# A gated linear recurrence on one core: projections, convolution and GELU of the next sequence inside the body of the present one

## The reference, cut to the stage that is changed

`x` is the normalized input of the stage (4 x 2 = 8 sequences of 256 tokens, 256 channels); HID is 320, KERNEL is 4.

## Time and profile before

| what | value |
|---|---|
| median of 3 runs | 7177.83 us (7176.45 to 7178.78) |
| the profiled execution's own time | 7175.3 us |
| its span in the trace | 7173.5 us |
| share of the span: TensorE / VectorE / ScalarE / GpSimd busy | 83% / 43% / 40% / 31% |
| first and last start of the output product (L344) | 1500.3 us and 1815.6 us |

### The profile page before, as it was taken

One profiled execution on the slowest core, in us unless ns is written; L12 is line 12 of the kernel. 1 busy time (PEld: TensorE's weight loads), 2 busy tenths in 40 slices (PEclk: granted clock), 3 DMA queues, 4 the chain that ended last, 5 costly groups with the idle time before them and its releaser, 6 DMA issues. The chain is left out here.

```text
span 7173.5 us, 125898 instructions
## 1 busy us (share of the span) xinstructions
PE 5933.8 (83%) x52932; PEld 3888.6 (54%) x52932; DVE 3095.2 (43%) x4518; ACT 2846.2 (40%) x5150; POOL 2242.8 (31%) x1577
## 2 busy tenths in 40 slices
PE   6777688955698868888888888888889998888999
PEld 5666466634466535555555555555644445665444
DVE  4333423232432335565555656555632115564211
ACT  2222334343343435455455454554531116674111
POOL 3333200000100025566655656555522220001222
PEclk8777788877788879889898889988889998889999
DMA  0000000000000000000000000000021110002111
GB/s 25 2 2 2 29 0 0 0 13 0 29 0 0 2 20 15 20 17 15 15 15 15 22 15 15 15 15 22 15 74 42 41 36 10 0 0 75 42 42 46
DMA packets 60565, 136.47 MB, mean 19 GB/s; under 512 B 11638, under 2 KB 24054, under 8 KB 58842
## 3 DMA queue, kind: packets, MB, share of 16 engines
q1 hardware_dynamic: 60122, 129.79, 5.4%
HBM read 127.26 MB, written 2.50 MB: 18 GB/s over the span
## 5 line engine op out<-in xcount | busy, mean ns | idle before, releaser
L569 PE MATMUL ps<-moe_xn_all,moe_w 128*128 128x512 f32 x1792 | 810.3, 595 | 0.0
L1399 PE MATMUL ps<-kda_xn_all,kda_w_front 128*128 128x512 f32 x808 | 464.4, 728 | 130.0 <-ACT kda_cv L1438 103.6
L569 PEld LDWEIGHTS ps<-moe_xn_all,moe_w 128*128 128x128 f32 x1792 | 341.2, 191 | 424.0 <-issue 423.3
L1688 POOL TENSOR_TENSOR kda_g<-kda_g,kda_f 128x512 f32<-128x512 f32 x225 | 422.9, 1879 | 458.1 <-DVE kda_rows L1680 451.4
L682 DVE TENSOR_TENSOR moe_h<-moe_silu,ps 128x512 f32<-128x512 f32 x224 | 154.0, 687 | 936.0 <-ACT moe_silu L624 928.6
L1511 DVE SCALAR_TENSOR_TENSOR kda_cv<-kda_pre,kda_w_front,kda_cv 128x1024 f32<-128x1024 f32 x297 | 542.2, 1826 | 3.6
L624 ACT ACTIVATE moe_silu<-ps 128x512 f32<-128x512 f32 x224 | 133.7, 597 | 986.5 <-PE ps L569 986.4
L525 POOL TENSOR_TENSOR moe_h<-moe_h,moe_cb 128x512 f32<-128x512 f32 x176 | 233.7, 1328 | 696.4 <-DVE moe_h L682 696.4
L579 PE MATMUL ps<-moe_h,moe_w 128*128 128x512 f32 x896 | 420.4, 592 | 0.0
L1680 POOL TENSOR_TENSOR kda_rows<-kda_q,kda_f 128x512 f32<-128x512 f32 x225 | 322.4, 1433 | 243.3 <-remote 215.2
L1399 PEld LDWEIGHTS ps<-kda_xn_all,kda_w_front 128*128 128x128 f32 x808 | 178.9, 233 | 346.4 <-issue 200.4
(11 more groups left out here) (504 smaller groups left out, 12830.9 us busy)
## 6 DMA issues: line engine op xcount, KB each, us to landing
kda_col<-kda_beta SPq DMA_DIRECT2D x34, 512.0 KB, 4.2
moe_w<-in_Mw SPq DMA_DIRECT2D x6, 2816.0 KB, 19.8
moe_cb<-kda_beta SPq DMA_DIRECT2D x64, 256.0 KB, 3.1
kda_w_front<-in_Kw SPq DMA_DIRECT2D x34, 455.0 KB, 4.9
moe_cb<-kda_beta SPq DMA_DIRECT2D x32, 224.0 KB, 2.9
kda_w_out<-in_Kw SPq DMA_DIRECT2D x32, 192.5 KB, 4.8
moe_cb<-kda_beta SPq DMA_DIRECT2D x32, 192.0 KB, 2.8
moe_cb<-kda_beta SPq DMA_DIRECT2D x32, 160.0 KB, 2.7
```

Source lines behind the costliest of these rows:

```text
L569: last = nc.tensor.matmul(ps_gu[u % 2][r], w13[:, k, i, r], n.xn[:, k, cols(c)], start=k == 0, stop=k == KD - 1)
L1399: last = nc.tensor.matmul(psum(g, FRONT + hf, BANK), w[:, at:at + P], xn_all[:, k, bass.ds(quad * QUAD + hf * BANK, BANK)], start=k == 0, ...
L1688: step(nc.gpsimd.tensor_tensor(halves(decay_g[:], h, 0), halves(decay_g[:], h, 0), second_total, ALU.mult))
```

```diff
+        xn_all = s.sb("xn_all", [P, KD, TOKENS + SEQ])
+        n = ln_setup(s, xn=xn_all)
...
+                step(nc.vector.memset(xn_all[:, :, TOKENS:], 0.0))
...
+        def project(ps, w, cols, done):
+            for t in range(HT):
+                for k in range(KD):
+                    last = nc.tensor.matmul(ps[:, t], w[:, k, t * P:(t + 1) * P], xn_all[:, k, cols], start=k == 0,
+                                            stop=k == KD - 1)
+            last.then_inc(done, 1)
+
+        def conv_in(act, ps):
+            act.wait_ge(m.rin_ready, 1)
+            for t in range(HT):
+                last = nc.scalar.activation(rbuf[:, t, CONV - 1:], ps[:, t], ACT.Identity, bias=vec[:, 1, t:t + 1])
+            last.then_inc(m.rin_in_sb, 1)
+
+        def gelu(act):
+            act.wait_ge(m.left_ready, 1)
+            for t in range(HT):
+                last = nc.scalar.activation(left[:, t], ps_left[:, t], ACT.Gelu_apprx_tanh, bias=vec[:, 0, t:t + 1])
+            last.then_inc(m.left_in_sb, 1)
+            act.wait_ge(m.left_in_sb, 1)
+
+        def conv(dve, step, t):
+            dve.wait_ge(m.rin_in_sb, 1)
+            step(nc.vector.tensor_scalar(u[:, t], rbuf[:, t, 0:SEQ], vec[:, 6, t:t + 1], vec[:, 2, t:t + 1], ALU.mult,
+                                         ALU.add))
+            for j in range(1, CONV):
+                step(nc.vector.scalar_tensor_tensor(u[:, t], rbuf[:, t, j:j + SEQ], vec[:, 6 + j, t:t + 1], u[:, t],
+                                                    ALU.mult, ALU.add))
+
+        with nc.Block() as block:
+            first = slice(0, SEQ)
+            @block.tensor
+            def _(pe):
+                project(ps_rin, wr, first, m.rin_ready)
+                project(ps_left, wl, first, m.left_ready)
+            @block.scalar
+            def _(act):
+                conv_in(act, ps_rin)
+                gelu(act)
+            @block.vector
+            def _(dve):
+                step = Chain(dve, m.dve_step)
+                for t in range(HT):
+                    conv(dve, step, t)
+        s.barrier()
+
         with nc.Fori(0, BATCH) as b:
+            following = bass.ds(b * SEQ + SEQ, SEQ)
             with nc.Block() as block:
                 @block.tensor
                 def _(pe):
-                    for ps, w, done in ((ps_rin, wr, m.rin_ready), (ps_left, wl, m.left_ready)):
...
-                    pe.wait_ge(m.u_ready, 1)
                     for ps, w in ((ps_ag, wa), (ps_ig, wi)):
...
                         last.then_inc(m.gates_ready, 1)
+                    pe.wait_ge(m.gates_in_sb, 1)
+                    project(ps_ag, wr, following, m.rin_ready)
+                    project(ps_left, wl, following, m.left_ready)
                     pe.wait_ge(m.hs_ready, 1)
...
                 @block.scalar
                 def _(act):
-                    act.wait_ge(m.rin_ready, 1)
...
-                    last.then_inc(m.left_in_sb, 1)
...
                     own(last)
+                    conv_in(act, ps_ag)
...
                     nc.scalar.activation(beta[:], a2[:], ACT.Sqrt).then_inc(m.beta_ready, 1)
+                    act.wait_ge(m.hs_ready, 1)
+                    gelu(act)
...
                 @block.vector
                 def _(dve):
-                    dve.wait_ge(m.rin_in_sb, 1)
-                    for t in range(HT):
...
                     dve.wait_ge(m.gates_in_sb, 2)
                     step(nc.vector.tensor_tensor(ig[:], ig[:], u[:], ALU.mult))
+                    conv(dve, step, 0)
                     dve.wait_ge(m.decay_ready, 1)
                     step(nc.vector.scalar_tensor_tensor(a2[:], a2[:], 2.0, beta[:], ALU.mult, ALU.mult))
                     nc.vector.tensor_scalar(a2[:], a2[:], 1e-12, None, ALU.max).then_inc(m.one_minus, 1)
+                    conv(dve, step, 1)
                     dve.wait_ge(m.beta_ready, 1)
...
-                    dve.wait_ge(m.left_in_sb, 1)
                     nc.vector.tensor_tensor(hs[:], hs[:], left[:], ALU.mult).then_inc(m.hs_ready, 1)
+                    conv(dve, step, 2)
                     dve.wait_ge(m.out_ready, 1)
```

More of the change, by code:

```diff
@@ L265, in rglru @@
         beta, hs = s.sb("beta", [P, HT, SEQ]), s.sb("hs", [P, HT, SEQ])
-        n = ln_setup(s)
+        xn_all = s.sb("xn_all", [P, KD, TOKENS + SEQ])
+        n = ln_setup(s, xn=xn_all)
         m = s.names("weights_in lam_step rin_ready rin_in_sb left_ready left_in_sb u_ready gates_ready "
```

## The result

The changed kernel takes 7103.73 us (median of 4 runs, 7101.16 to 7104.74), the kernel before 7177.14 us beside it: a ratio of 0.9898 with a 95% interval of 0.9886 to 0.9910.

A forecast was written before the change was run, and what follows sets the result against it. No engine was taken as the limit: each body is a serial chain over TensorE, ScalarE and VectorE, closed by a barrier. Eight bodies losing 9.9 us give 79 us, less 14 us ahead, 65 us: 7113 us, between 7098 and 7128 us.

The forecast's parts named there:

- the head of the serial body: Right projection, move into rbuf and whole convolution before the gate products: forecast to leave the chain, 11.71 us per body.
- the move: Move into rbuf on ScalarE, between tanh and Ln: forecast to count fully on the chain, 1.21 us per body.
- waiting for the projection: Following sequence's projections on TensorE behind the gate products, during sigmoid and tanh: 0.3 us of waiting allowed per body.
- the third of the convolution that sticks out: Second third of the convolution, 2.02 us, in VectorE's 1.73 us wait before L403: forecast to stick out by 0.3 us.
- one reading of the forecast: First third of the convolution, 2.02 us, was to fit VectorE's idle 4.54 us before L400, less what the move takes.
- The strongest way to a slower kernel: Everything moved stays on the chain, with two 1.28 us table loads around the move: 12.1 us, about 7195 us; slower 0.02.
- GELU under the output product: GELU on ScalarE and the convolution's last third lie under the output product, which leaves VectorE idle 5.24 us before L414.
- The block ahead of the loop: New block before the loop: the head once, 11.7 us, a barrier and block start, about 2 us, and small work: 14 us.

## Why the prediction was right, and where its sum was off

**The main cause** is that the head of the serial body, the right projection, its move and the convolution (11.71 us in a body of 44.37 us), no longer stands before the gate products but runs in the body before, most of it under other engines' work. A body shrank to 33.81 us, and the stage from 382.24 to 310.97 us: 71.3 us, of 71.5 us by which the traces differ. With the convolution alone put back in front of the gate products, a body grew by 5.96 us and the stage by 44.4 us, so more than half of the gain is the convolution's 6 us, times eight. The rest of the head, the right projection and its move (5.66 us), was not put back alone; that it left the head is read from the trace.

**What comes back on the chain was sized right.** The forecast was 1.21 us for the move, 0.3 us of waiting for the projection and 0.3 us for the third of the convolution that sticks out. Between the second sigmoid on ScalarE and VectorE's first product of the decay the body grew from 6.81 us to 8.28 us, by 1.47 us, and from there to the product with beta from 3.27 to 3.47 us, by 0.20 us. The 6.81 us reach from this row of the kernel before to 1581.88:

```profile
1575.07 1.20 ACT L363 ACTIVATE lru_ig<-ps,lru_vec 128x256 f32<-128x256 f32 x3 [2.68 <-PE ps L338]
```

With all work for the following sequence removed from the body (every body then uses the first sequence's values) both pieces were back at 6.82 and 3.26 us. With the move made twice the first piece grew by another 1.10 us, so the move is fully on the chain even though VectorE waits 2.33 us behind it: VectorE waits for ScalarE, and ScalarE itself has no wait there beyond 0.27 us. For the same reason one reading of the forecast was off without harm: it took the move's time out of VectorE's idle 4.54 us, but the move lengthens that stretch too, and 2.33 us were left behind the first third of the convolution where that reading gives 1.31 us.

**The move needed no table load of its own.** The strongest way to a slower kernel had two loads of 1.28 us around the move. The trace has one load behind it, the one that Ln needed before too, and none in front. The Trainium skill, "ScalarE: Activation LUTs", section "Table sets: the hidden batching unit", says that cheap functions such as identity are in every set. The trace agrees: the move starts 0.27 us after the tanh, with no load between, and a body has 5 loads where it had 6. The load that went stood in front of the same move in the kernel before, where the move was the first activation of a body (1.28 us from 1552.32).

**GELU and the left projection were not on the chain.** In the kernel before, TensorE waited 4.73 us for the convolution after the left projection, and ScalarE 8.88 us for the gate product after GELU and one table load. With the left half alone done in its own body again, the body was 33.81 us and the stage 310.93 us. The forecast put GELU under the output product, which holds, but it needed no such place.

**Where the sum was off: it held the rest of the body constant.** The forecast took 9.9 us off each body; the trace shows 44.37 - 33.81 = 10.56 us:

| term, us per body | forecast | measured |
|---|---|---|
| head leaves the chain | -11.71 | -11.71 |
| move and wait for the projection | +1.51 | +1.47 |
| convolution that sticks out | +0.30 | +0.20 |
| first gate product and output product | 0 | -0.36 (6.64 + 5.03 to 6.48 + 4.83) |
| residual add to first matmul | 0 | -0.15 (2.89 to 2.74) |
| sum | -9.90 | -10.55 |

The measured column is for one body, with the two products as means over eight. Eight bodies gave 84.5 us, not 79 us. The block ahead of the loop cost 13.0 us, not 14 us: the loop's first matmul came 24.10 us after the stage's first centring operation before and 37.11 us after. So the sum is 84.5 - 13.0 = 71.5 us (71.3 us between the stage's marks) where the forecast had 65 us. What was mis-sized most is the rest of the body, the last two terms of the table, which the forecast left at nothing.

That the end fell inside the forecast's range was also luck: the attention stage, which no kernel here changed, took only 1.8 us less after the change than before, and with the convolution put back, and with the hidden work left out, it took some 16 us less again. With that the changed kernel would have ended near 7087 us, below the range from 7098 us.

**The largest part of the small miss, 2.9 of 6.5 us, is in TensorE's first gate product and output product, and goes with its granted clock.** These are stretches of the kernel after, with TensorE's granted clock as the share of full speed in the third column from the right: gate products and output product of the second body, then of the last one (stretch, us, busy us and count of PE, PEld, DVE, ACT, POOL, clock, DMA share, GB/s):

```profile
1514.50:1524.30 9.80, 9.75 (x38) 8.28 (x39) 0.00 (x0) 2.24 (x5) 0.00 (x0) 0.83 0.00 0
1539.90:1545.40 5.50, 5.47 (x12) 3.87 (x12) 1.75 (x4) 1.21 (x3) 0.00 (x0) 0.50 0.00 0
1717.00:1728.10 11.10, 11.03 (x37) 9.23 (x38) 0.00 (x0) 2.26 (x4) 0.00 (x0) 0.72 0.00 0
1743.80:1748.30 4.50, 4.45 (x12) 3.35 (x12) 1.71 (x4) 1.17 (x3) 0.00 (x0) 0.64 0.00 0
```

The same two stretches in one body of the kernel before:

```profile
1564.50:1575.10 10.60, 10.53 (x36) 8.55 (x36) 0.00 (x0) 1.23 (x4) 0.00 (x0) 0.76 0.00 0
1589.00:1594.20 5.20, 5.03 (x12) 3.74 (x12) 0.00 (x0) 0.00 (x0) 0.00 (x0) 0.57 0.00 0
```

and in one body of the kernel with the hidden work left out:

```profile
1574.40:1583.90 9.50, 9.42 (x36) 7.75 (x36) 0.00 (x0) 2.28 (x4) 0.00 (x0) 0.85 0.00 0
1597.90:1602.40 4.50, 4.45 (x12) 3.31 (x12) 0.00 (x0) 0.00 (x0) 0.00 (x0) 0.64 0.00 0
```

The product that was granted less took longer: the output product 5.47 us at 0.50, 5.03 us at 0.57 and 4.45 us at 0.64, the gate products 11.03 us at 0.72, 10.53 us at 0.76, 9.75 us at 0.83 and 9.42 us at 0.85. At 0.50 the output product ran at the lower level, 1.2 GHz, from end to end; the others have both levels in them.

Within the kernel after alone the two products traded places: up to the third body the output product took 5.49 us, as in the second,

```profile
1539.93 5.49 PE L393 MATMUL ps<-lru_hs,lru_wo 128*128 128x256 f32 x12 [10.51 <-DVE lru_hs L439]
...
1743.79 4.47 PE L393 MATMUL ps<-lru_hs,lru_wo 128*128 128x256 f32 x12 [10.51 <-DVE lru_hs L439]
```

and from the fourth on 4.31 to 4.47 us, while the first gate product took 5.81 us up to the fourth (5.93 us in the first) and 7.06 to 7.14 us from the fifth on. The fourth body, with both short, took 32.64 us, the later ones up to 34.13 us. TensorE's idle time before the output product was the same 10.51 us in both rows. Before the change it was 14.02 us and the product took 5.03 us; with the hidden work left out it was 14.01 us and the product took 4.47 us. So the idle time before a product does not order these times. Nor does the amount of work between: with no matmul between them the two products together took 11.67 us before the change and 10.12 us with the hidden work left out; with 24 between them 11.31 us after the change and 10.58 us with the move made twice. What sets where in a body the lower level falls was not tried, and stays open. Between these kernels it came to as much as 1.55 us per body, as much as the terms that were argued about.

## What to carry to other kernels

Where each body is a serial chain closed by a barrier, read the head off the timeline of one body and ask what of it depends only on the input; for each piece find the wait that it fits into, and price what it adds on the engine that carries the chain there, even if the engine behind it waits. Do not hold TensorE's products constant when a body changes its length: in these kernels the same two products took between 10.1 and 11.7 us per body. And where variants differ by less than some 20 us of 7100, compare the changed stage in the traces, not only the ends.

## What was not expected

A stage that no kernel here changed, the grouped attention, varied by up to 18 us. Rows of the groups that write the normalized input of that stage and of the two expert stages, in the kernel after (min/median/max ns, first to last start in us):

```profile
L214 DVE TENSOR_TENSOR gqa_xn_all<-ps,net_x_all x4: 1225/1225/1225, 5851.1 to 5860.9; 128x1024 f32<-128x1024 f32 x4
```
```profile
L214 DVE TENSOR_TENSOR moe_xn_all<-ps,net_x_all x8: 1224/1224/1225, 5230.0 to 6484.6; 128x1024 f32<-128x1024 f32 x8
```

and with the convolution put back at the head of the body:

```profile
L214 DVE TENSOR_TENSOR gqa_xn_all<-ps,net_x_all x4: 1224/1224/1225, 5898.3 to 5907.8; 128x1024 f32<-128x1024 f32 x4
```
```profile
L214 DVE TENSOR_TENSOR moe_xn_all<-ps,net_x_all x8: 1223/1224/1224, 5278.0 to 6515.6; 128x1024 f32<-128x1024 f32 x8
```

From the first start of the one to the last start of the other it is 633.5 us in the kernel after, 617.3 us with the convolution put back, and by the same rows 635.3 us before the change, 617.1 us with the hidden work left out, 633.4 us with the move made twice and 627.3 us with the left half in its own body. The granted clock over 100 us in the middle of the stage goes roughly with it: 0.81 in the kernel before, in the kernel after and with the move made twice, 0.83 with the left half in its own body, 0.85 with the hidden work left out, 0.88 with the convolution put back. This is the largest part of why the kernel with the convolution put back lost some 33 us while its changed stage lost 44.4 us, and why the one with the hidden work left out gained more than its loop shows. In the comparison of before and after the stage differs by 1.8 us, so the gain does not rest on it. Each trace is one execution, but the runs of one kernel lay within 3.6 to 8.6 us of each other, so a difference of 16 us belongs at least in part to the kernel as built and not to the execution; what in it shifts the clock of an unchanged stage stays open.
